# Merged row extremes, ln and exp for reciprocals, and projections moved into the column softmax, in a four-layer kernel on one Trainium2 core

## The chip, the core and the metric

The kernel runs on one NeuronCore of a Trainium2 chip. The metric is the device time of one execution in microseconds (us). The engines are PE (TensorE, with its weight loads shown as PEld), DVE (VectorE), ACT (ScalarE), POOL (GpSimd) and SP (SyncE, which issues the transfers).

## What is computed

Four layers on x of 2 x 2048 tokens with 128 features; each adds an attention and a feed-forward part of the normalised x. The change touches parts of three of them (cut):

```python
x = x + mamba(ln(x)) + mixture_of_32_experts(ln(x))                        # layer 0
x = x + linear_attention(ln(x)) + four_routed_experts(ln(x))               # layer 1: e = exp(..), cumulative sums over tokens
x = x + causal_attention(ln(x)) + ln(x) @ sign(weight).T                   # layer 2
x = x + embed_attention(ln(x)) + routed_dense_attention(ln(x))             # layer 3

# layer 2: 16 heads of 8 features, rotary; 6 dot, 4 hyperbolic, 6 cosine heads
outs = [sdpa(q[:, :6], k[:, :6], v[:, :6], 1 / sqrt(8)),
        hyp_attn(q[:, 6:10], k[:, 6:10], v[:, 6:10], curvature),           # scores 1 / (eps + arccosh(..))
        sdpa(qn[:, 10:], kn[:, 10:], v[:, 10:], sqrt(8))]                  # q and k normalised
# layer 3, embed attention: softmax over the QUERY axis
A = softmax(einsum('neax,nebx->neab', Q, K), axis=2); Out = einsum('neab,neax->neax', A, V)
# layer 3, routed: top 3 of 8 heads by sigmoid(x @ Ws), heads of 64
attn = softmax(q * 64 ** -0.5 @ k.T); proj = (attn @ v) @ Wo + bo; y = sum(proj * scores over heads)
```

The reshapes of the embed attention make 16 blocks of the sequence out of the 16 heads, so it has 32 "heads" of 2048 positions.

## The kernel before

x and xn (normalised) stay in SBUF with the 128 features in the partitions and the 4096 tokens in the free dimension, in f32. Every function opens a `Scope` for its tiles and semaphores and an `nc.Block` with one program for each engine. A block starts when the one before it has ended on all engines, so the kernel is a chain of stages, and inside a stage the engines run against each other by semaphores. T is 4096, S 2048, CH 512 columns, NT 32 tiles of 128 tokens, ST 16 tiles a batch, B 2 batches.

The stages that are touched, in their order:

- `cumulative_attention` (line 751): DVE alone scans e along the tokens, takes the reciprocal of the sums, multiplies e by it and by the keys, scans again, multiplies by the values and adds to x; two batches of 2048 columns.
- `route_softmax` (773), with `router_logits` (626): for each of 32 token tiles one f32 matmul of the tokens with the router and two matmuls of one contraction row that add the two biases, all into one bank; DVE copies the logits out.
- `head_inputs` (948): the rotated q and k of layer 2, in 16 steps of 512 tokens (q 8, k 8). In a step PE makes the projection and the turned projection and sums squares; DVE rotates; ACT squares and takes two square roots; DVE takes a reciprocal, forms the factor f, scales; ACT and DVE split the result into bf16 parts; SP stores them as q_stack and k_stack.
- `row_extremes` (1152), called twice, as dot_max and hyp_min: the greatest (or least) score of each row, for each of 6 dot heads and 4 hyperbolic heads in both batches. PE writes the scores of one row tile of up to 2048 columns, DVE reduces them to one column. `store_rows` brings the maxima of dot to DRAM as extra rows of the dot pass's q.
- `causal_pass` (1212), called as dot, cos and (with more work between) hypb: per pair of heads v and per step n (80 of them, the two batches in turn) PE makes two score tiles 128x512, ACT takes the exp of both, and PE weighs: P with v beside ones, into one bank that DVE collects four times per head pair. The score ring has three slots. The order was dot_max, dot, cos, hyp_min, hypb.
- In `causal_attention` (1340) the stage divide takes the reciprocal of all sums z, 128x4096, on DVE, then multiplies.
- `project_parts` (stage l3p) makes q and k of the embed attention in three bf16 parts and stores them in 96 transfers of 8 rows, in the layout (part, feature, head, block, token).
- `column_softmax_sums` (1580, stage cs): per head and token tile of keys t (16), PE makes two halves of 1024 scores, DVE takes the maximum of each half, ACT takes the exp with its sum, and with a lag of ten tiles PE adds the weighted exps into r_ps; every eighth tile DVE and ACT have small steps (`gaps`, `weights`) that bring the two halves to one maximum. SP loads q and k of the next heads in 24 transfers a head and stores r.
- `project_rows` (stage fp) and `project_values` (stage pv): q, k and v of the routed attention by f32 matmuls, copied out by ACT and DVE and stored to DRAM as qf, kf and vf, before `start_output` (1829, stage start), which transposes the routing weights and x and adds the biases to make the first output sums, and `dense_attention` (stage da), which loads qf, kf and vf.

Of the kernel before, what the change touches and what calls it, by code (L numbers as in the profile page):

```python
# [13 lines left out]
F32 = mybir.dt.float32  # L14
BF16 = mybir.dt.bfloat16
ALU = mybir.AluOpType
# [555 lines left out]
def build(nc, io):  # L572
    Scope.ended = []
    with ExitStack() as top:
# [39 lines left out]
        with Scope(nc, "l3w") as sc:  # L614
            wt = sc.sb("wt", [128, p.n])
            W = {k: p.view(wt, k) for k in p.at}
            load(nc, "load_l3", [(wt[:, :], io["pack_l3"])])
            norm(nc, "ln3", x, xn, C["ones"], C["eps5"])
            embed_attention(nc, x, xn, C, W, io)
            acc = sc.sb("acc", [128, NT, D])  # L620
            routed_attention(nc, x, xn, C, W, acc)
            store(nc, [(io["out"].rearrange("(t p) d -> p t d", p=128), acc[:, :, :])])
# [4 lines left out]
def router_logits(pe, ps, src, w, n, biases=None, ones=None):  # L627


    for t in range(NT):  # L630
        out = ps[:, t * n:(t + 1) * n]
        last = not biases
        mm = pe.matmul(out, src[:, t * 128:(t + 1) * 128], w, start=True, stop=last)
        for k, b in enumerate(biases or []):
            mm = pe.matmul(out, ones, b, start=False, stop=(k == len(biases) - 1))
    return mm
# [114 lines left out]
def cumulative_attention(nc, x, e, keys, values, one):  # L751

    with Scope(nc, "cumulative") as sc:
        sums = sc.sb("sums", [128, T])
        own, weighted = sc.sem("dve_step"), sc.sem("weighted")
        with nc.Block() as block:
            @block.vector
            def _(dve):
                steps = Steps(dve, own)
                ones = one.to_broadcast([128, S])  # L760
                for b in range(B):
                    at = slice(b * S, (b + 1) * S)
                    steps(dve.tensor_tensor_scan(sums[:, at], ones, e[:, at], 0.0, ALU.mult, ALU.add))
                    steps(dve.reciprocal(sums[:, at], sums[:, at]))
                    steps(dve.tensor_tensor(e[:, at], e[:, at], sums[:, at], ALU.mult))
                    steps(dve.tensor_tensor(e[:, at], e[:, at], keys[:, at], ALU.mult))
# [5 lines left out]
def route_softmax(nc, src, router, biases, ones_row, tri, w):  # L772

    with Scope(nc, "route1") as sc:
# [3 lines left out]
        ps = sc.ps("ps", [128, NT * NE1])  # L778
        own, logits_ready, shifted, exped = sc.sem("dve_step"), sc.sem("logits_ready"), sc.sem("shifted"), sc.sem("exped")
        with nc.Block() as block:  # L780
            @block.tensor
            def _(pe):
                router_logits(pe, ps, src, router, NE1, biases, ones_row).then_inc(logits_ready, 1)
# [7 lines left out]
            def _(dve):  # L791
                steps = Steps(dve, own)
                dve.wait_ge(logits_ready, 1)
                steps(dve.tensor_copy(logit[:, :, :].rearrange("p t e -> p (t e)"), ps[:, :]))
# [154 lines left out]
def head_inputs(nc, xn, W, cos, sin, jobs):  # L949
# [5 lines left out]
    names = ("projected", "rotated", "squared", "summed", "timed", "clipped", "rooted", "scaled", "high", "rested", "mid",  # L955
             "low", "t_high", "t_rested", "t_mid", "t_low", "stored", "dve_step")
    with Scope(nc, "hi") as sc:
        (projected, rotated, squared, summed, timed, clipped, rooted, scaled, high, rested, mid, low, t_high, t_rested, t_mid,
# [17 lines left out]
        with nc.Block() as block:  # L976
# [19 lines left out]
            def _(act):  # L996
                def square(n):
# [5 lines left out]
                def time_of(n):  # L1003
# [3 lines left out]
                    act.activation(time[:, n % 4, :], n_ps[:, n % 2, :], ACT.Sqrt, bias=W["inv_c"]).then_inc(timed, 1)  # L1007
# [20 lines left out]
            def _(dve):  # L1028
# [19 lines left out]
                def scale(n):  # L1048
# [4 lines left out]
                    steps(dve.reciprocal(f[:, n % 4, :], f[:, n % 4, :]))  # L1053
# [96 lines left out]


def row_extremes(nc, name, loads, rows, heads, m, op, mask, ident_b):

    with Scope(nc, name) as sc:
        q, k = sc.sb("q", [64 + rows, 2, S], BF16), sc.sb("k", [64 + rows, 2, S], BF16)
        mt = sc.sb("mt", [128, 2, ST])
        ps = sc.ps("ps", [128, 2, S])
        loaded = [sc.sem("loaded0"), sc.sem("loaded1")]  # L1160
        scored, reduced, kept, alone = sc.sem("scored"), sc.sem("reduced"), sc.sem("kept"), sc.sem("dve_waits")
        n_dma = [0]
        pairs = heads // 2
        with nc.Block() as block:
            @block.sync
            def _(sp):
                with sp.Fori(0, B) as b:
                    with sp.Fori(0, pairs) as hp:
                        for p in range(2):

                            sp.wait_ge(scored, ((b * pairs + hp) * 2 + (p + 1 - 2)) * ST + 2 * ST)
                            n_dma[0] = sum(loads(sp, q[o:o + rows, p, :], k[o:o + rows, p, :], hp * 2 + p, b, loaded[p])
                                           for o in (0, 64))

            @block.tensor
            def _(pe):
                pe.sem_inc(scored, 2 * ST)
                with pe.Fori(0, B * pairs) as hp:
                    for p in range(2):
                        pe.wait_ge(loaded[p], (hp + 1) * (16 * n_dma[0]))  # L1180
                        for i in range(ST):

                            pe.wait_ge(reduced, (hp * 2 + p) * ST + (i + 1))
                            n = (i + 1) * 128
                            for o in range(0, n, CH):
                                w = min(CH, n - o)
                                diagonal = o + w == n
                                half = slice(64 * (o // CH % 2), 64 * (o // CH % 2) + rows)
                                mm = pe.matmul(ps[:, i % 2, o:o + w], q[half, p, i * 128:(i + 1) * 128], k[half, p, o:o + w],
                                               start=True, stop=not diagonal)  # L1190
                                if diagonal:
                                    mm = pe.matmul(ps[:, i % 2, n - 128:n], ident_b, mask, start=False, stop=True)  # L1192
                            mm.then_inc(scored, 1)

            @block.vector
            def _(dve):
                dve.sem_inc(reduced, 2)
                with dve.Fori(0, B * pairs) as hp:
                    for p in range(2):
                        for i in range(ST):  # L1200
                            dve.wait_ge(scored, (hp * 2 + p) * ST + (i + 1 + 2 * ST))
                            n = (i + 1) * 128
                            dve.tensor_reduce(mt[:, p, i:i + 1], ps[:, i % 2, 0:n], AX.X, op).then_inc(reduced, 1)  # L1203
                        wait(dve, reduced, (hp * 2 + p) * ST + (ST + 2), alone)
                        dve.tensor_copy(m[:, bass.ds((hp * 2 + p) * ST, ST)], mt[:, p, :]).then_inc(kept, 1)
                        wait(dve, kept, hp * 2 + (p + 1), alone)

# [131 lines left out]

def causal_attention(nc, x, xn, C, W, io, ident_b, masks):  # L1340
    with Scope(nc, "l2") as sc:
# [28 lines left out]
        row_extremes(nc, "dot_max", dot_loads, 48, N_DOT, m, ALU.max, masks["neg_qk"], ident_b)  # L1370
# [1125 lines left out]
```

## Time and profile before

| | us |
|---|---|
| median of 3 runs | 7710.29 (7709.41 to 7713.49) |
| profiled execution, its own time | 7716.94 |
| its span in the trace | 7715.2 |

| stage | from | to | us |
|---|---|---|---|
| cumulative_attention | 1615 | 1678 | 63 |
| route_softmax, logits | 1678 | 1724 | 47 |
| head_inputs | 2135 | 2323 | 188 |
| dot_max, store_rows, dot, cos, hyp_min | 2335 | 3357 | 1022 |
| hypb | 3370 | 4323 | 953 |
| l2o divide | 4337 | 4367 | 30 |
| l3p | 4416 | 4529 | 113 |
| cs | 4541 | 5848 | 1307 |
| fp, pv | 5927 | 6029 | 102 |
| start | 6030 | 6091 | 61 |
| da | 6091 | 7706 | 1615 |

How to read it: each profile row names its line, engine, operation and tile, and in brackets how long the engine was idle before it and what ended that. The span of the trace is the profiled execution without what lies before its first and behind its last instruction. Over the span DVE is busy 68%, PE 69%, ACT 50% and POOL 19%, which says little, since the stages have different limits; the windows by stage say more. The granted clock is TensorE's, as a share of its full speed.

### The profile page before, as it was taken

The numbers are of one execution on the slowest core, as the hardware profiler recorded it, in microseconds if no ns is written. First come the engines' busy times: TensorE is split into PE (matmuls) and PEld (weight loads), VectorE is DVE, ScalarE is ACT, GpSimd is POOL, SyncE is SP. The second block draws the span as 40 slices with busy tenths as digits, with TensorE's granted clock in tenths as the row PEclk, the third lists the DMA queues.
The fourth block names the chain that finished last, engine by engine and source line by source line (L and its number), as shares of the span: only waits on it lengthen the run. The fifth ranks groups of instructions, "written<-read, shape, count | busy, mean of one in ns | idle before, by whom it ended". The sixth has DMA issues, their size and how long they took to land. (4 is left out here: it accounts for less than half of the span.)

```text
span 7715.2 us, 82833 instructions
## 1 busy us (share of the span) xinstructions
PE 5338.0 (69%) x23111; PEld 1825.7 (24%) x23111; DVE 5234.0 (68%) x5896; ACT 3855.8 (50%) x5302; POOL 1488.6 (19%) x695
## 2 busy tenths in 40 slices
PE   5466669959746777743233326666665799999999
PEld 2122234333211111100000101111112344444443
DVE  3688744453478400478888649999994388888887
ACT  4333222223430366349889539999993233333333
POOL 0244400000010000000000000000000177777776
PEclk7777789969865688655555669999998799999999
DMA  0000000000012111100000021110112211111110
GB/s 16 4 0 0 4 19 0 14 0 0 4 68 47 25 23 26 35 19 0 12 1 0 34 45 22 22 22 19 20 22 78 91 28 28 28 28 28 28 26 13
DMA packets 75941, 174.05 MB, mean 23 GB/s; under 512 B 38626, under 2 KB 46958, under 8 KB 67278
## 3 DMA queue, kind: packets, MB, share of 16 engines
q1 hardware_dynamic: 75614, 170.09, 9.3%
q8 instruction: 157, 2.57, 0.1%
q14 instruction: 170, 1.39, 0.1%
HBM read 118.80 MB, written 51.23 MB: 22 GB/s over the span
## 5 line engine op out<-in xcount | busy, mean ns | idle before, releaser
L1705 ACT ACTIVATE cs_E<-cs_s_ps,cs_neg 128x1024 f32<-128x1024 f32 x1024 | 1140.7, 1114 | 120.8 <-DVE cs_neg L1756 120.7
L1756 DVE TENSOR_REDUCE cs_neg<-cs_s_ps 128x1 f32<-128x1024 f32 x1024 | 1173.0, 1216 | 27.1 <-PE cs_s_ps L1667 17.3
L2024 ACT ACTIVATE da_P<-da_P 128x1024 f32<-128x1024 f32 x512 | 541.2, 1057 | 932.1 <-DVE da_P L2099 913.2
L2065 POOL TENSOR_TENSOR da_psum<-da_psum,da_P 128x1024 f32<-128x1024 f32 x384 | 905.5, 2358 | 365.4 <-ACT da_P L2024 331.5
L2082 DVE TENSOR_REDUCE da_mx<-da_s_ps 128x1 f32<-128x1024 f32 x512 | 623.9, 1220 | 198.5 <-PE da_s_ps L1948 198.4
L1667 PE MATMUL cs_s_ps<-cs_q,cs_k 64*128 64x512 bf16 x2048 | 405.6, 394 | 413.2 <-ACT cs_E L1705 394.0
L1289 PE MATMUL hypb_o_ps<-hypb_P,hypb_vq 128*32 128x512 f32 (+3 forms) x640 | 193.6, 933 | 607.6 <-DVEq L1503 404.3
L2099 DVE TENSOR_TENSOR da_P<-da_s_ps,da_lift 128x1024 f32<-128x1024 f32 x512 | 600.7, 1215 | 4.9 <-PE da_s_ps L1952 3.4
L2062 POOL TENSOR_TENSOR da_psum<-da_P 128x1024 f32<-128x1024 f32 x64 | 150.3, 2349 | 2346.7 <-ACT da_P L2024 2346.6
L1948 PE MATMUL da_s_ps<-da_k,da_q 64*128 64x512 f32 x2048 | 553.2, 618 | 22.5 <-DMA da_v<-vf 15.9
L1678 PE MATMUL cs_r_ps<-cs_E,cs_w 128*32 128x512 f32 x4096 | 549.1, 610 | 1.3 <-DVE cs_w L1739 1.3
L1962 PE MATMUL da_o_ps<-da_P,da_v 128*64 128x512 f32 x2048 | 495.9, 605 | 0.0
L1952 PE MATMUL da_s_ps<-da_q,da_k 64*128 64x512 f32 x2048 | 482.8, 590 | 0.0
L478 PE MATMUL scan_y_ps<-scan_hC,consts 128*128 128x512 f32 x512 | 347.5, 816 | 143.9 <-POOL scan_hC L514 142.0
L514 POOL TENSOR_TENSOR scan_hC<-scan_h,scan_c_sb 128x1024 f32<-128x1024 f32 x128 | 301.4, 2355 | 642.6 <-DVE scan_h L537 642.6
L1667 PEld LDWEIGHTS cs_s_ps<-cs_q,cs_k 64*128 64x128 bf16 x2048 | 98.2, 93 | 1003.2 <-ACT cs_E L1705 976.2
L500 ACT ACTIVATE scan_dA<-mamba_dts,mamba_wt 128x1024 f32 x128 | 147.1, 1150 | 341.5 <-DVE scan_h L537 332.7
L1203 DVE TENSOR_REDUCE dot_max_mt<-dot_max_ps 128x1 f32<-128x128 f32 (+3 forms) x192 | 236.0, 1285 | 55.7 <-PE dot_max_ps L1192 53.1
L1076 POOL TENSOR_TENSOR hi_t_rest<-hi_time,hi_t_parts 128x512 f32<-128x512 f32 x16 | 18.9, 1182 | 1319.5 <-ACT hi_t_parts L1016 1319.5
L1952 PEld LDWEIGHTS da_s_ps<-da_q,da_k 64*128 64x128 f32 x2048 | 197.8, 187 | 240.0 <-issue 225.6
L1319 ACT ACTIVATE cos_P<-cos_s_ps 128x1024 f32<-128x1024 f32 (+1 forms) x240 | 196.0, 937 | 87.8 <-PE cos_s_ps L1278 80.9
L1948 PEld LDWEIGHTS da_s_ps<-da_k,da_q 64*128 64x128 f32 x2048 | 175.7, 186 | 223.0 <-DVE da_mx L2082 123.9
(425 smaller groups left out, 8987.7 us busy)
## 6 DMA issues: line engine op xcount, KB each, us to landing
da_q<-qf SPq DMA_DIRECT2D x32, 512.0 KB, 7.0
da_k<-kf SPq DMA_DIRECT2D x32, 512.0 KB, 9.0
cs_q<-q_parts SPq DMA_DIRECT2D x384, 32.0 KB
cs_k<-k_parts SPq DMA_DIRECT2D x384, 32.0 KB
qf<-fp_out SPq DMA_DIRECT2D x4, 2048.0 KB, 6.3
kf<-fp_out SPq DMA_DIRECT2D x4, 2048.0 KB, 6.3
vf<-pv_V SPq DMA_DIRECT2D x32, 256.0 KB, 3.4
da_v<-vf SPq DMA_DIRECT2D x16, 512.0 KB, 11.4
```

Of the source, the lines that this page charges most:

```text
L478: mm = pe.matmul(y_ps[:, k, q * CH:(q + 1) * CH], ident, hC[:, k, q * CH:(q + 1) * CH], start=first, stop=last)
L1667: mm = pe.matmul(s_ps[:, seg.slot(u, RING, 2), c * CH:(c + 1) * CH], k[half, p, i * 128:(i + 1) * 128], q[half, p, at], start=True, stop=True)
L1678: mm = pe.matmul(r_ps[32 * a:32 * a + 32, t // ST % 2, :], weight, E[:, seg.slot(t, E_RING), a // 2, (a % 2) * CH:(a % 2 + 1) * CH], start ...
L1705: act.activation(E[:, seg.slot(t, E_RING), h, :], s_ps[:, seg.slot(u, RING, 2), :], ACT.Exp, bias=neg[:, g, j, h:h + 1], accum_out=z[:, g, ...
L1756: dve.tensor_reduce(neg[:, g, j, h:h + 1], s_ps[:, seg.slot(u, RING, 2), :], AX.X, ALU.max, negate=True).then_inc(maxed, 1)
L1948: mm = pe.matmul(s_ps[:, slot, c, :], q[half(c), p, tile * 128:(tile + 1) * 128], k[half(c), p, part * CH:(part + 1) * CH], start=True, st ...
L1952: mm = pe.matmul(s_ps[:, slot, c, :], k[half(c), p, kt * 128:(kt + 1) * 128], q[half(c), p, (quad % CPB) * CH:(quad % CPB + 1) * CH], star ...
L1962: mm = pe.matmul(o_ps[half(c), :], v[:, p, 2 * u + c, :], P[:, g % RING, c, :], start=(u == 0), stop=(u == UNITS - 1))
L2024: act.activation(P[:, g % RING, :, :], P[:, g % RING, :, :], ACT.Exp).then_inc(exped, 1)
L2065: pool.tensor_tensor(psum[:, :, :], psum[:, :, :], P[:, g % RING, :, :], ALU.add).then_inc(pooled, 1)
L2082: dve.tensor_reduce(mx[:, g // UNITS % 2, g % UNITS // 2, g % 2:g % 2 + 1], s_ps[:, slot, :, :].rearrange("p c n -> p (c n)"), AX.X, ALU.m ...
L2099: dve.tensor_tensor(P[:, g % RING, :, :], s_ps[:, slot, :, :], lift[:, quad % 2, :].unsqueeze(1).to_broadcast([128, 2, CH]), ALU.add).then ...
```

## The change

- `cumulative_attention`: ACT forms the reciprocal as exp(-ln(sums)) in 512-column pieces; DVE scans both batches first and multiplies e by the keys ahead of the division.
- `route_softmax`: each bias is spread over the partitions by one matmul, and DVE adds both to all logits.
- `head_inputs`: the square roots and the reciprocal become ln and exp on ACT.
- `row_extremes` is deleted. A new `paired_pass` does a causal pass and the extremes of other heads in one stage: cos carries dot's maxima, and then dot carries hyp's minima. `causal_pass` stays for hypb. Score ring two slots, extreme ring three banks, two extremes after each step n, all loops unrolled, loads double buffered.
- divide: ln and exp on ACT in place of the reciprocal.
- `project_parts` stores 128 rows x 4096 at once (6 transfers); `column_softmax_sums` reads that layout, in 24 transfers a head of 16 blocks of 128 tokens per row.
- `column_softmax_sums` also makes q, k and v of the routed attention for one token tile per head (at tiles 3, 8 and 13), copied by ACT and stored by SP; r_ps has one bank, and the collect moves from tile 12 to tile 9. `project_rows` and `project_values` are deleted.
- `start_output`: the next transposes go ahead of the sums, and ACT copies the sums.

```diff
 def cumulative_attention(nc, x, e, keys, values, one):
+                for c in range(NC):
+                    if c % CPB == 0:
+                        act.wait_ge(summed, c // CPB + 1)
+                    steps(act.activation(cols(inv, c), cols(sums, c), ACT.Ln))
+                    act.activation(cols(inv, c), cols(inv, c), ACT.Exp, scale=-1.0).then_inc(inverted, 1)
-                    steps(dve.reciprocal(sums[:, at], sums[:, at]))
...
 def head_inputs(...)
-                    act.activation(f[:, n % 4, :], f[:, n % 4, :], ACT.Sqrt).then_inc(rooted, 1)
+                    steps(act.activation(f[:, n % 4, :], f[:, n % 4, :], ACT.Ln))
+                    act.activation(f[:, n % 4, :], f[:, n % 4, :], ACT.Exp, scale=-0.5).then_inc(rooted, 1)
-                    steps(dve.reciprocal(f[:, n % 4, :], f[:, n % 4, :]))
...
+def paired_pass(nc, name, loads, rows, pairs, head0, values, o_dram, z_dram, mask_b, ident_b, ext):
+    SP_RING, P_RING, M_RING, PER_N = 2, 4, 3, 2
+    chunks = [(i, o, min(CH, (i + 1) * 128 - o)) for i in range(ST) for o in range(0, (i + 1) * 128, CH)]
...
+                    score(hp, 0)
+                    score(hp, 1)
+                    for n in range(0, nh, 2):
+                        if n + 2 < nh:
+                            score(hp, n + 2)
+                            score(hp, n + 3)
+                        for u in range(PER_N * n, min(PER_N * (n + 2), n_units[hp])):
+                            extreme(first_unit[hp] + u)
+                        weigh(hp, n)
+                        weigh(hp, n + 1)
...
+                for tile in (q[:, :, :, :], k[:, :, :, :], qm[:, :, :], km[:, :, :]):
+                    dve.memset(tile, 0.0).then_inc(cleared, 1)
...
+                    dve.wait_ge(m_scored, u + 1)
+                    dve.tensor_reduce(mu[:, x % 2, i, o // CH:o // CH + 1], m_ps[:, u % M_RING, 0:w], AX.X, ext["op"]).then_inc(reduced, 1)
...
 def column_softmax_sums(nc, qd, kd, r_dram, xn, side_weights, side_dram):
-                                sp.dma_start(dst[at, p, :], src[stack[slot], :, bass.ds(head, 1), :].rearrange("x e n -> x (e n)"))\
-                                  .then_inc(loaded[p], 16)
+                                sp.dma_start(dst[at, p, :].rearrange("x (c e t) -> x c e t", c=16, e=1),
+                                             src[stack[slot], :, :, bass.ds(head, 1), :]).then_inc(loaded[p], 16)
...
+                    if kind < 2:
+                        for j in range(4):
+                            mm = pe.matmul(side_ps[:, j * 128:(j + 1) * 128], side_weights[kind][:, j * 128:(j + 1) * 128], tile,
+                                           start=True, stop=True)
+                    else:
+                        mm = pe.matmul(side_ps[:, :], tile, side_weights[2], start=True, stop=True)
...
                         if seg.it is not None or t >= LAG:
                             add_up(seg, t - LAG)
+                        if t % ST in SIDE_AT:
+                            side(seg, t // ST, SIDE_AT.index(t % ST))
...
+                        if t % ST - 1 in SIDE_AT:
+                            act.wait_ge(side_made, seg.count(3, 3 * e + kind + 7))
+                            act.activation(side_sb[:, e % 2, kind, :], side_ps[:, :], ACT.Copy).then_inc(side_copied, 1)
```

## Rows read from the trace of the kernel before

**Rows 1.** Busy time by window: us, engines (instructions), granted clock, DMA share, GB/s
```profile
2335.00:2598.00 263.00, 182.48 (x672) 42.39 (x672) 238.40 (x206) 0.00 (x0) 0.00 (x0) 0.50 0.18 36
2606.00:2894.00 288.00, 218.03 (x1632) 57.82 (x1632) 8.30 (x12) 199.57 (x243) 4.09 (x8) 0.87 0.12 23
2894.00:3177.00 283.00, 221.22 (x1632) 57.77 (x1632) 8.31 (x12) 196.04 (x240) 3.99 (x7) 0.86 0.12 23
3177.00:3357.00 180.00, 121.60 (x448) 28.25 (x448) 159.03 (x137) 0.00 (x0) 0.00 (x0) 0.50 0.19 40
4541.00:5848.00 1307.00, 892.22 (x6144) 179.57 (x6144) 1246.47 (x1442) 1177.03 (x2112) 0.00 (x0) 0.98 0.10 21
5927.00:6029.00 102.00, 86.18 (x192) 37.65 (x192) 22.12 (x32) 38.23 (x64) 0.00 (x0) 0.94 0.62 247
```

**Rows 2.** Timeline of the cosine pass: start, us, engine, line, operation, idle before it
```profile
2946.30 1.06 PE L1289 MATMUL cos_o_ps<-cos_P,cos_vq 128*32 128x512 f32 x8
...
2950.79 17.63 ACT L1319 ACTIVATE cos_P<-cos_s_ps 128x1024 f32<-128x1024 f32 x19 [0.51 <-PE cos_s_ps L1274]
...
2962.93 0.61 PE L1274 MATMUL cos_s_ps<-cos_q,cos_k 48*128 48x512 bf16 x4
...
2963.47 1.36 PE L1289 MATMUL cos_o_ps<-cos_P,cos_vq 128*32 128x512 f32 x8
```

**Rows 3.** Timeline of the stage dot_max, DVE
```profile
2342.90 0.42 DVE L1203 TENSOR_REDUCE dot_max_mt<-dot_max_ps 128x1 f32<-128x256 f32 x1 [0.26 <-PE dot_max_ps L1192]
...
2343.55 0.56 DVE L1203 TENSOR_REDUCE dot_max_mt<-dot_max_ps 128x1 f32<-128x384 f32 x1 [0.23 <-PE dot_max_ps L1192]
```

**Rows 4.** Tile cs_q: durations least/median/greatest in ns, first and last start, shape
```profile
L1715 DVE MEMSET cs_q<- x1: 1765/1765/1765, 4540.9 to 4540.9; 128x2048 uint32 x1
```

**Rows 5.** Timeline of the routed attention, PE
```profile
6504.88 1.16 PE L1987 MATMUL da_x_ps<-l3w_wt,da_o_sb 128*128 x8
```

**Rows 6.** Timeline of the column softmax; last, by line: busy, mean ns, idle before
```profile
4901.12 6.88 DVE L1756 TENSOR_REDUCE cs_neg<-cs_s_ps 128x1 f32<-128x1024 f32 x6
...
4906.09 0.39 PE L1667 MATMUL cs_s_ps<-cs_q,cs_k 64*128 64x512 bf16 x2
...
L1756 DVE TENSOR_REDUCE cs_neg<-cs_s_ps 128x1 f32<-128x1024 f32 x1024 | 1173.0, 1216 | 27.1 <-PE cs_s_ps L1667 17.3 <-issue 9.7
```

**Rows 7.** Timeline of SP's queue in l3p
```profile
4478.82 47.67 SPq L2219 DMA_DIRECT2D k_parts<-l3p_parts  x48
```

**Rows 8.** DMAs of line 145: ns least/median/greatest
```profile
L145 SPq DMA_DIRECT2D l3a_r<-r x16: 302/2089/2805, 5849.9 to 5875.6; - x16
```

**Rows 9.** Timeline of SP's queue in head_inputs
```profile
2300.62 9.09 SPq L1091 DMA_DIRECT2D k_stack<-hi_parts  x6
```

**Rows 10.** By line: ns least/median/greatest; L1053: busy us, mean ns, idle before
```profile
L764 DVE RECIPROCAL cumulative_sums<-cumulative_sums x2: 12953/12953/12953, 1619.5 to 1650.6; 128x2048 f32<-128x2048 f32 x2
...
L1053 DVE RECIPROCAL hi_f<-hi_f 128x512 f32<-128x512 f32 x16 | 53.6, 3348 | 0.3
...
L1392 DVE RECIPROCAL l2o_z<-l2o_z x1: 25753/25753/25753, 4336.5 to 4336.5; 128x4096 f32<-128x4096 f32 x1
```

**Rows 11.** Timeline of one step of head_inputs
```profile
2207.47 0.63 ACT L1001 ACTIVATE hi_sq<-hi_a 128x512 f32<-128x512 f32 x1 [6.50 <-DVE hi_a L1039]
...
2211.72 1.82 PE L984 MATMUL hi_t_ps<-xn,l2w_wt 128*128 128x512 f32 x2
...
2215.61 0.68 DVE L1037 TENSOR_TENSOR hi_turned<-hi_t_ps,l2p_sin 128x512 f32<-128x512 f32 x1
...
2217.78 0.63 ACT L1001 ACTIVATE hi_sq<-hi_a 128x512 f32<-128x512 f32 x1 [6.51 <-DVE hi_a L1039]
```

**Rows 12.** Timeline of the router's logits
```profile
1723.35 0.92 PEld L635 LDWEIGHTS route_ps<-l_wt 1*128 1x128 f32 x4
...
1724.40 0.29 DVE L794 COPY route_logit<-route_ps 128x128 f32<-128x128 f32 x1 [47.12 <-PE route_ps L635]
```

**Rows 13.** Timeline of start_output, PE
```profile
6038.92 0.80 PE L1850 MATMUL start_a_ps<-consts,x 128*128 128x128 f32 x2 [0.77 <-DVE start_sT L1860]
```

More of the change, by code:

```diff
@@ L618, in build, with router_logits @@
             norm(nc, "ln3", x, xn, C["ones"], C["eps5"])
-            embed_attention(nc, x, xn, C, W, io)
+            qf = nc.dram_tensor("qf", (NH3 * DH3, T), F32).ap()
+            kf = nc.dram_tensor("kf", (NH3 * DH3, T), F32).ap()
+            vf = nc.dram_tensor("vf", (NH3, 128, NT, DH3), F32).ap()
+            embed_attention(nc, x, xn, C, W, io, qf, kf, vf)
             acc = sc.sb("acc", [128, NT, D])
-            routed_attention(nc, x, xn, C, W, acc)
+            routed_attention(nc, x, xn, C, W, qf, kf, vf, acc)
             store(nc, [(io["out"].rearrange("(t p) d -> p t d", p=128), acc[:, :, :])])
-def router_logits(pe, ps, src, w, n, biases=None, ones=None):
+def router_logits(pe, ps, src, w, n):
     for t in range(NT):
[L631 to L635, printed above, removed]
+        mm = pe.matmul(ps[:, t * n:(t + 1) * n], src[:, t * 128:(t + 1) * 128], w, start=True, stop=True)
     return mm
@@ L792, in _ @@
                 steps = Steps(dve, own)
+                dve.wait_ge(biases_ready, 1)
+                steps(dve.tensor_copy(b_sb[:, :, :], b_ps[:, :, :]))
                 dve.wait_ge(logits_ready, 1)
-                steps(dve.tensor_copy(logit[:, :, :].rearrange("p t e -> p (t e)"), ps[:, :]))
+                logits = ps[:, :].rearrange("p (t e) -> p t e", e=NE1)
+                for k in range(len(biases)):
+                    spread = b_sb[:, k, :].unsqueeze(1).to_broadcast([128, NT, NE1])
+                    steps(dve.tensor_tensor(logit[:, :, :], logit[:, :, :] if k else logits, spread, ALU.add))
                 top_mask(dve, steps, logit[:, :, :], sel[:, :, :], 2, NE1, tri, gt[:, :, :, :], eq[:, :, :, :], rank[:, :, :])
@@ L996, in _ @@
             def _(act):
+                act.preload_act_table_set("natural_log_exp_and_others")
+                steps = Steps(act, act_step)
                 def square(n):
@@ L1149, in load_stacks @@
     return 2
[L1152 to L1206, printed above, removed]
@@ L1368, in dot_loads, with cos_loads, pairs_of @@
             return load_stacks(sp, q, k, qd, kd, head, b, sem)
-        row_extremes(nc, "dot_max", dot_loads, 48, N_DOT, m, ALU.max, masks["neg_qk"], ident_b)
-        store_rows(nc, "dot_m", m[:, :], B * N_DOT * ST, m_dot, ident_b, True)
+        def cos_loads(sp, q, k, head, b, sem):
+            return load_stacks(sp, q, k, qd, kd, head + (N_DOT + N_HYP), b, sem)
+        def pairs_of(hp):
+            return [(b, hp * 2 + v) for v in range(2) for b in range(B)]
+        paired_pass(nc, "cos", cos_loads, 48, (HEADS - N_DOT - N_HYP) // 2, N_DOT + N_HYP, values, o_dram, z_dram, masks["neg_kq"], ident_b,
+                    dict(items=[pairs_of(hp) for hp in range(N_DOT // 2)], loads=dot_loads, rows=48, heads=N_DOT, m=m, op=ALU.max,
+                         mask=masks["neg_qk"], none=-3e38))
+        store_rows(nc, "dot_rows", m[:, :], B * N_DOT * ST, m_dot, ident_b, True)
         m_rows = m_dot.rearrange("q (b h i) t -> q b h (i t)", b=B, h=N_DOT)
@@ L1711, in _ @@
                 segments(act, emit)
+            @block.gpsimd
+            def _(pool):
+                with pool.Fori(0, NHD // 2) as it:
+                    for p in range(2):
+                        wait(pool, side_made, it * 6 + (3 * p + 3), pool_waits)
+                        pool.tensor_copy(side_x[:, p, :], xn[:, bass.ds(it * 256 + p * 128, 128)]).then_inc(side_staged, 1)
             @block.vector
@@ L1838, in _, with turn @@
             def _(pe):
-                for q in range(NT // 4):
+                def turn(q):
                     if q >= 2:
@@ L1844, in _ @@
                     mm.then_inc(turned, 1)
+                turn(0)
+                for q in range(NT // 4):
+                    if q + 1 < NT // 4:
+                        turn(q + 1)
+                    if q >= 2:
+                        pe.wait_ge(copied[q % 2], q // 2)
                     pe.wait_ge(turned_sb, q + 1)
-                    if q >= 2:
-                        pe.wait_ge(copied, q - 1)
                     for t in range(4):
```

344 lines of the change are left out of this document (228 added, 116 removed).

## The prediction

> **What bounds the kernel now.** I read the busy times by window first, for the six stages that the change touches most [rows 1]. Stages run one after another, so a stage's time is its own. In the two extreme stages (the first and fourth window) ACT is idle and DVE is busy 238 of 263 and 159 of 180 us; in the two softmax passes (second and third) DVE is nearly idle, and PE with 218 to 221 and ACT with 196 to 200 of about 285 us share the bound. Each half has free what the other needs. In the column softmax (fifth window) DVE is busy 1246 and ACT 1177 of 1307 us: DVE sets the pace, and PE is busy 892. The sixth window is the projections for the routed attention, a stage of PE and stores. In the cosine pass's timeline two steps n are four score matmuls, after which PE's next begin 0.54 us later, and eight weighing records in 1.06 us; ACT makes 19 exps in 17.63 us, 0.93 each [rows 2]. At ACT's rate a head pair is 80 × 0.93 = 74 us and three are 223; the pass took 283, so some 20 a pair go to loads that nothing hides.
>
> **Merged extremes.** What goes: 263 + 288 + 283 + 180 = 1014 us [rows 1]. What comes: two passes of three head pairs; the cosine pass carries twelve dot maxima, the dot pass eight hyperbolic minima, four per head pair, so five pairs have items and dot's third has none. An item is 40 reduces of at most 512 columns (mean 435). A reduce of 256 columns takes 0.42 us and one of 384 takes 0.56 [rows 3]: 1.09 ns a column more, so 0.61 for 435. Per two steps n: PE 0.54 scores + 1.06 weighing + 4 × 0.135 extremes (a quarter of four scores) = 2.14; ACT 2 × 0.93 = 1.86; DVE 4 × 0.61 = 2.44. These don't quite overlap: with three extreme banks the fourth reduce of a step needs the first done, and PE stands in weighing and scores between. Round that ring: last chunk visible 0.25 (as the waits of [rows 3]) + weighing 1.06 + scores 0.54 + next chunk visible 0.25 + its reduce 0.66 = 2.75 us. A head pair has 28 full steps at 2.75, 12 diagonal ones at about 2.4, four collects (0.7) and four item ends (0.5): 77 + 29 + 2.8 + 2 = 110. Five make 550. Dot's third pair goes at ACT's rate with its loads made ahead, 75. Each pass first clears its tiles on DVE, twice what one 128x2048 takes (1.77 us) for q and k and once for qm and km, 10.6 us [rows 4], then waits for the first pair's loads, of which I put 12.5 on the path (the 20 above, less what is issued while the tiles are cleared): 46 for both; two ends with their last stores, an estimate, 11. Sum 550 + 75 + 46 + 11 = 682, **−332**. From below: DVE alone, at 0.54 a chunk if the fixed part is hidden back to back (an estimate), 4 × 40 × 0.54 and the collects, 92 a pair, −422. From above: 130 a pair, −232. I take 110, because the ring's pieces are rows.
>
> **Projections into the column softmax.** The sixth window goes: **−102** [rows 1]. Per head (32 of them) PE gets eight 128-column f32 matmuls and one of 512, ACT three copies 128x512, at tiles 3, 8 and 13; SP three stores more; POOL a copy that nobody queues behind. Four such matmuls of 128 columns take 1.16 us [rows 5], one of 512 takes 86.2/96 = 0.90 (the sixth window's matmuls), so PE adds some 3.1 us a head, and ACT 3 × 0.63 = 1.9 (a 128x512 op, [rows 11]). What hides them: DVE's maxima follow each other at 1.147 us (six in 6.88), and PE's scores are ready 0.37 us ahead of the maximum that reads them (ready 4906.09 + 0.39, read 4901.12 + 5 × 1.147); over the stage the maxima wait only 27.1 us [rows 6]. After DVE's gap and weight steps the scores are some way further ahead. A side step of about 1.0 delays scores by up to 0.7 more than that slack, an ACT copy the exp that frees a bank. Three of them: 2.1 us a head, and 0.2 for the collect that now waits for sums just made (one bank instead of two). 32 × 2.3 = 74. From below all is hidden (the gap steps give slack back), from above nothing is: 3.1 + 1.9 + 0.6 = 5.6, 179. The loads: 24 a head as before, now 128 runs of 256 bytes each instead of 8 of 4 KB. Nearest rows: a store of 256 such runs takes 0.99 us (48 in 47.67), a load of 256 runs of 512 bytes 2.09 [rows 7, 8]; so 0.5 to 1.05 us for 128, 12 to 25 a head, under its 1307/32 = 40.8: only the first load is on the path, +8 (+2 to +16). Together **+82**, range +20 to +195.
>
> A rule speaks against these loads. The trace moves 256-byte runs at 48 × 64 KB in 47.67 us, 64 GB/s, and 512-byte runs at 128 KB in 2.09, 63 GB/s: the smaller run isn't dearer by the byte [rows 7, 8]. The Trainium skill, "DMA: Bandwidth & Descriptors", section "Specifications", wants at least 512 bytes a transfer for line rate, and below that a read-modify-write. By that rule, at twice the time for a byte, the 24 loads take up to 50 us a head in place of 25, and the stage is bound by them; the stores' row doesn't bear that out. The case is D below, where its price comes from rows.
>
> **Parts stores.** l3p stores 96 times 64 KB of 8 rows, 0.99 us each: 95 us of a stage of 113, with 16 us before the first store and 2 after the last [rows 7]. Six stores of 1 MB are issued at 1.5 us each (six in 9.09, same size and type) [rows 9] and the last lands, an estimate, 14 us after (4 to 23): stage 113 → 16 + 9 + 14 = 39, **−74** (−65 to −84).
>
> **Reciprocals.** cumulative_attention: two of 12.95 us go [rows 10]; ACT's ln and exp in 512-column pieces (0.63 each) run beside DVE's second scan and product, 9 us against 11: **−26**. l2o: 25.75 goes, two ACT ops of 128x4096 come on the same chain [rows 10]; eight 512s at 0.63 [rows 11] would be 5.0, and at the 0.30 that the second 512 of a 1024 adds (0.93, [rows 2]) 2.7; the middle, 3.9 each: **−18** (−16 to −20). head_inputs, 16 steps of 10.31 us: DVE's reciprocal (53.6 us over the stage's 16, 3.35 each) goes, ACT gets two more ops; the scaled factor then comes some 2.7 us earlier, and the next to be late is PE's turned projection, which ends 6.07 into the step (2213.54 − 2207.47); from there to the next square there are three DVE ops, 2.17 us (2215.61 to 2217.78): 8.24. 16 × 2.07 = 33, less the ends: **−31** [rows 11]. At best 7.66 a step (PE at the higher clock; it is at half here), −38; if ln and exp lengthen more, −25.
>
> **The rest.** route_softmax: 32 tiles in 47.1 us, 1.47 each, of which the weight loads of the two biases fill 0.92; without them some 0.53 each [rows 12]: 32 × 0.94 = 30, plus two DVE adds hidden by nothing (0.6) and one copy less: **−30**. start_output: seven waits of 0.77 go [rows 13]: **−5**. One DVE scaling more: **+1**.
>
> Sum: −332 − 102 + 82 − 74 − 26 − 18 − 31 − 30 − 5 + 1 = **−535**. The profiled execution took 7716.9 (span 7715.2); the median of the runs is 7710.3, 6.6 less. 7716.9 − 535 − 6.6 = 7175.
>
> **Rivals.** (A) The passes are bound by DVE alone, 92 a pair, because the ring's pieces overlap better than I add them. For it: reduces back to back cost less than single ones; against: PE's order is fixed. 5 × 18 = 90 less: 7085. (B) PE falls to the lower clock or engines take turns in the merged passes. For it: the extreme stages run at a granted 0.50 [rows 1]; against: the softmax passes, with PE busy 0.76 of the time, had 0.86 to 0.87, and the merged ones keep PE as busy. PE's 1.84 in the ring doubled gives some 156 a pair: +230, 7405. (C) Nothing of the side work hides in the column softmax: 195 instead of 82: 7288. For it: the slack of 0.37 is less than any side step. (D) Slower than before: the column softmax becomes bound by SP's transfers, 24 × 128 + 2048 = 5120 packets a head. At the rate of the stores' row (3.9 ns) that is 20 us, at the load's row (8.2 ns) 42, level with DVE's head. It decides from 43 us on, and to eat the whole gain a head must take 40.8 + (535 + 82 + 15)/32 = 60.5 us, 11.8 ns a packet; at 12.6 ns a head takes 64.5, +758 in place of +82: 7851. Against it: no row is dearer than 8.2.
>
> **How the numbers follow.** Forecast 55% (7130 to 7235), A 18%, C 10%, B 13%, D 2%, the rest between. Range: A's time and the low bounds of the small terms at the low end, C's and 130 a pair at the high end: 7070 to 7300; B and D stay out. What a measurement of this kernel can tell from no change is about 0.2%, 15 us. Only D and a gross form of B and C together reach there: faster 0.96, same 0.01, slower 0.03.
>
> **What would show it.** In the profile after: each paired pass with items some 110 us a pair, DVE busy some 85% of it, idle ended by PE's extreme matmuls (A: DVE near 100%; B: granted clock 0.5); column softmax 1370 to 1400 with the maxima's idle time up from 27 to some 100 us and ended by PE's scores (D: ended by DMA); 24 loads at 0.5 to 1.05 us each; l3p 39 us; head_inputs steps of 8.25 ended by PE's turned projection; stages fp and pv gone. The forecast is wrong if the merged passes aren't near 110 a pair, or if the side steps cost far from 2 us a head.

## The result and the profile after

| | before | changed | |
|---|---|---|---|
| median, us | 7711.03 (7709.41 to 7713.49, 4 runs) | 7345.22 (7339.35 to 7357.31, 4 runs) | ratio 0.953, 95% interval 0.951 to 0.954 |
| profiled execution, us | 7716.94 | 7357.31 | |

The change saves 366 us where 535 were forecast: 7345 against 7175, and above the range's 7300. Stage by stage, each from its first instruction to the first of the next stage touched, in the two profiles:

| stage | before | after | measured | forecast |
|---|---|---|---|---|
| cumulative_attention and router logits | 109.4 | 51.2 | −58 | −56 |
| head_inputs with the projection of v | 197.0 | 183.5 | −13.5 | −31 |
| extremes and passes, store_rows, hyp's rows | 1035.9 | 817.9 | −218 | −332 |
| l2o | 94.8 | 76.4 | −18 | −18 |
| l3p | 111.8 | 32.1 | −80 | −74 |
| column softmax | 1309.0 | 1427.2 | +118 | +82 |
| load_r to start_output, with fp and pv | 180.7 | 79.9 | −101 | −102 |
| start_output | 60.6 | 51.9 | −9 | −5 |
| routed attention | 1614.9 | 1627.6 | +13 | 0 |

The spans differ by 360: what lies ahead of cumulative_attention, which nobody touched, took 7 us longer in this profile. Four stages make the miss: the passes (114), the column softmax (36), head_inputs (17) and the routed attention (13); the other rows came out some 11 us better than forecast.

The windows of the changed stages, to be read against [rows 1] (columns as there; the two passes, then the column softmax):

```profile
2271.00:2711.00 440.00, 350.26 (x2310) 102.86 (x2310) 284.62 (x516) 203.69 (x240) 5.39 (x8) 0.87 0.20 37
2711.00:3089.00 378.00, 294.11 (x2083) 85.44 (x2083) 197.24 (x356) 204.21 (x247) 5.43 (x8) 0.90 0.18 37
4159.00:5585.00 1426.00, 1028.38 (x6720) 250.53 (x6720) 1266.92 (x1442) 1216.04 (x2208) 9.46 (x32) 0.93 0.28 37
```

In the first, DVE is busy 285 of 440 us and PE 350: neither is full. The forecast wanted DVE at 85%; it is at 65. In the column softmax, busy time rises by 20 us on DVE and the stage by 118, so most of the loss is waiting, at a granted clock of 0.93 where it was 0.98. DVE's maxima wait 125.7 us there, 116.5 of them for PE's scores, where they waited 27.1 [rows 6] (by line):

```profile
L1950 DVE TENSOR_REDUCE cs_neg<-cs_s_ps 128x1 f32<-128x1024 f32 x1024 | 1188.6, 1218 | 125.7 <-PE cs_s_ps L1830 116.5 <-issue 3.5
```

A pair of steps of the cosine pass in the changed kernel (timeline; start, us, engine, line):

```profile
2350.21 0.61 PE L1394 MATMUL cos_s_ps<-cos_q,cos_k 64*128 64x512 bf16 x4
...
2350.65 0.38 PE L1420 MATMUL cos_m_ps<-cos_km,cos_qm 64*128 64x512 bf16 x2
...
2351.07 2.22 DVE L1461 TENSOR_REDUCE cos_mu<-cos_m_ps 128x1 f32<-128x512 f32 x4 [0.83 <-PE cos_m_ps L1420]
...
2351.81 0.39 PE L1420 MATMUL cos_m_ps<-cos_km,cos_qm 64*128 64x512 bf16 x1 [0.30 <-DVE cos_mu L1461]
2352.13 1.06 PE L1408 MATMUL cos_o_ps<-cos_P,cos_vq 128*32 128x512 f32 x8
2353.13 0.61 PE L1394 MATMUL cos_s_ps<-cos_q,cos_k 64*128 64x512 bf16 x4
```

This is the ring of the prediction: scores at 2350.21, first chunk at 2350.65, its reduce from 2351.07, the fourth chunk only when that reduce is done (2351.81), then the weighing, then the next scores at 2353.13. DVE had been idle for 0.83 us when its first chunk came. The length is 2.92, not 2.75. The first chunk is seen 0.42 us after PE takes it up, not 0.25; the other pieces are 0.32 from the last chunk to the weighing (0.25 said), 1.00 for the weighing (1.06), 0.44 for the scores (0.54) and 0.74 from the first reduce to the fourth chunk (0.66). A pair on the diagonal is longer still; these are the first scores of four such pairs in a row, and one mask:

```profile
2328.45 0.39 PE L1394 MATMUL cos_s_ps<-cos_q,cos_k 64*128 64x512 bf16 x2
2328.77 0.28 PE L1398 MATMUL cos_s_ps<-l2w_masks,ident_b 128*128 128x128 bf16 x2
...
2332.07 0.34 PE L1394 MATMUL cos_s_ps<-cos_q,cos_k 64*128 64x384 bf16 x2
...
2335.64 0.28 PE L1394 MATMUL cos_s_ps<-cos_q,cos_k 64*128 64x256 bf16 x2
...
2338.95 0.23 PE L1394 MATMUL cos_s_ps<-cos_q,cos_k 64*128 64x128 bf16 x2
```

3.62, 3.57, 3.31, and 2.92 to the next: 13.4 for four, where the prediction had 2.4 each. The masks stand between the scores, 0.22 us for the two of a step, and the scores of the two steps no longer follow each other directly: in the first of the four, the first chunk comes 1.08 us after the first score (2328.45 to 2329.53), not 0.44. Chunks that end on the diagonal have a mask too.

head_inputs, one step (timeline):

```profile
2153.32 1.28 POOL L1104 TENSOR_TENSOR hi_t_rest<-hi_time,hi_t_parts 128x512 f32<-128x512 f32 x1 [6.80 <-ACT hi_t_parts L1045]
2153.41 1.92 PE L1008 MATMUL hi_t_ps<-xn,l2w_wt 128*128 128x512 f32 x2
2153.50 1.65 DVE L1089 TENSOR_TENSOR hi_rest<-hi_a,hi_parts 128x512 f32<-128x512 f32 x1
...
2154.56 1.60 POOL L1108 TENSOR_TENSOR hi_t_parts<-hi_t_rest,hi_t_parts 128x512 bf16<-128x512 f32 x1
2155.07 1.64 DVE L1093 TENSOR_TENSOR hi_parts<-hi_rest,hi_parts 128x512 bf16<-128x512 f32 x1
```

DVE's two subtractions take 1.65 and 1.64 us. In the kernel before the same two took 0.68 and 0.69, as most of what DVE did while POOL ran was the long reciprocal. Each now ends some 0.55 us behind a POOL operation, as if it had begun when that ended.

The column softmax, where a head's last sums are collected (timeline from tile 9 on):

```profile
4942.19 0.69 DVE L1940 COPY cs_r_sb<-cs_r_ps 128x512 f32<-128x512 f32 x1
...
4943.03 1.06 PE L1841 MATMUL cs_r_ps<-cs_E,cs_w 128*32 128x512 f32 x8
...
4945.31 0.39 PE L1830 MATMUL cs_s_ps<-cs_q,cs_k 64*128 64x512 bf16 x2 [1.22 <-ACT cs_E L1884]
...
4946.89 0.39 PE L1830 MATMUL cs_s_ps<-cs_q,cs_k 64*128 64x512 bf16 x2 [1.19 <-ACT cs_E L1884]
4947.21 1.41 PE L1841 MATMUL cs_r_ps<-cs_E,cs_w 128*32 128x512 f32 x8
...
4949.21 2.36 DVE L1950 TENSOR_REDUCE cs_neg<-cs_s_ps 128x1 f32<-128x1024 f32 x2 [0.66 <-PE cs_s_ps L1830]
```

The granted clock there, by window (columns as in [rows 1]):

```profile
4944.00:4947.50 3.50, 1.09 (x12) 0.35 (x12) 3.50 (x5) 3.45 (x6) 0.00 (x0) 1.00 0.01 2
4947.50:4951.50 4.00, 4.00 (x22) 0.50 (x14) 3.34 (x3) 3.66 (x8) 0.00 (x0) 0.57 0.00 0
```

DVE does its weight steps and the collect one after the other at tile 9; the next exps come late, PE has little to do for 3.5 us (busy 1.09), and the granted clock falls to 0.5 of full speed, the 1.2 GHz level, for some 4 us, in which the maxima wait 0.66 for scores. The stage has 30 stretches at the lower level, the one in which it begins among them, for 32 heads; the kernel before had five.

l3p does what was forecast: three stores at a time, issued in 1.8 us each group, the second at the stage's end.

### The profile page after: what moved, and what is told of

Read it like the earlier page. It is cut to its first block and busy times, and to the rows that moved or that the text cites. A ratio compares the mean times of both kernels' runs of the same rounds, so it can differ in the third digit from the quotient of the medians.

```text
span 7355.2 us, 82138 instructions
## 1 busy us (share of the span) xinstructions
PE 5250.9 (71%) x23371; PEld 1830.1 (25%) x23371; DVE 5228.6 (71%) x6330; ACT 3903.9 (53%) x5386; POOL 1509.5 (21%) x727
## 5 line engine op out<-in xcount | busy, mean ns | idle before, releaser
L1950 DVE TENSOR_REDUCE cs_neg<-cs_s_ps 128x1 f32<-128x1024 f32 x1024 | 1188.6, 1218 | 125.7 <-PE cs_s_ps L1830 116.5
L1841 PE MATMUL cs_r_ps<-cs_E,cs_w 128*32 128x512 f32 x4096 | 583.5, 645 | 1.7 <-DVE cs_w L1933 1.7
L1461 DVE TENSOR_REDUCE cos_mu<-cos_m_ps 128x1 f32<-128x512 f32 (+1 forms) x480 | 262.3, 605 | 138.2 <-PE cos_m_ps L1420 93.2
L1449 ACT ACTIVATE dot_P<-dot_s_ps 128x1024 f32<-128x1024 f32 (+1 forms) x240 | 202.2, 894 | 181.1 <-PE dot_s_ps L1398 121.5
```

The lines of the kernel that those rows point to most:

```text
L1449: act.activation(P[:, n % P_RING, :, lo:CH], s_ps[:, n % SP_RING, :, lo:CH], ACT.Exp).then_inc(exped, 1)
L1841: mm = pe.matmul(r_ps[32 * a:32 * a + 32, :], weight, E[:, seg.slot(t, E_RING), a // 2, (a % 2) * CH:(a % 2 + 1) * CH], start=(i == 0), st ...
L1950: dve.tensor_reduce(neg[:, g, j, h:h + 1], s_ps[:, seg.slot(u, RING, 2), :], AX.X, ALU.max, negate=True).then_inc(maxed, 1)
```

## The experiments

Each edits the changed kernel and, but for the last, was run once, beside the kernel before on its chip (7708.7 or 7710.8). Stage times are read as in the table above. They vary where the code is the same: the passes take 809 to 818 us in the six kernels that share them, the column softmax 1420 to 1427 in the five that share it.

**Order of the merged passes, one chunk after each step.**

```diff
-                        if n + 2 < nh:
-                            score(hp, n + 2)
-                            score(hp, n + 3)
-                        for u in range(PER_N * n, min(PER_N * (n + 2), n_units[hp])):
-                            extreme(first_unit[hp] + u)
-                        weigh(hp, n)
-                        weigh(hp, n + 1)
+                        units = list(range(PER_N * n, min(PER_N * (n + 2), n_units[hp])))
+                        for step, at in ((score, n + 2), (score, n + 3), (weigh, n), (weigh, n + 1)):
+                            if at < nh:
+                                step(hp, at)
+                            if units:
+                                extreme(first_unit[hp] + units.pop(0))
```

> One edit to the changed kernel: in the merged passes PE issues one extreme chunk after each of its two scores and two weighings, in place of four chunks in a row before the weighings. Ring theory: a full pair of steps (2.95 us in the profile after) is last chunk 0.3, weighing 1.0, scores 0.53, first chunk visible 0.42, its reduce 0.7, all in turn, while DVE's four reduces are only some 2.3. Then the pair of steps falls to 2.4 to 2.5, the head pairs with items from 130 to some 105, and the kernel by 100 to 140 us. Rival, DVE's reduces set the pace: no change over 15 us. Rival, the granted clock's falls at the ends of head pairs cost the most: a gain under 40 us.

Measured: 7414.2; the passes take 889 us in place of 818. None of the three foresaw a loss. The timeline of this kernel says why:

```profile
2642.67 1.05 PE L1408 MATMUL cos_o_ps<-cos_P,cos_vq 128*32 128x512 f32 x4
2643.66 0.39 PE L1420 MATMUL cos_m_ps<-cos_km,cos_qm 64*128 64x512 bf16 x1
2643.97 1.05 PE L1408 MATMUL cos_o_ps<-cos_P,cos_vq 128*32 128x512 f32 x4
```

Four weighing records alone take 1.05 us, as long as eight in a row (1.06 above). Two steps n write four different groups of 32 columns of the array, and these run at once when nothing stands between them. The edit broke that up and gave PE some 1 us more for each pair of steps; PE is busy 430 of 478 us in the first pass. The Trainium skill, "TensorEngine Tiling (Array Packing)", section "Key Properties", says that tiles work independently and can multiply in parallel; these rows agree. What falls is the edit, not the ring: the run doesn't test the ring, because it made PE the bound.

**Two extreme banks in place of three.**

```diff
-    SP_RING, P_RING, M_RING, PER_N = 2, 4, 3, 2
+    SP_RING, P_RING, M_RING, PER_N = 2, 4, 2, 2
```

> One number of the changed kernel: the ring of extreme banks of the merged passes has two banks in place of three. Ring theory: the fourth chunk now waits for the second reduce of its own group in place of the first, so a pair of steps gets one reduce longer, 2.95 to 3.5, and the passes 85 to 115 us longer over five head pairs of 40. Rival, DVE's reduces or the clock set the pace: the passes change by less than 30 us.

Measured: 7483.33; the passes take 949 us, 131 more. More than the 85 to 115 of the ring theory, and far from the 30 of its rivals: one reduce more in the ring is paid for in every pair of steps. In the timeline of the cosine pass, where the granted clock is 1.00, a full pair of steps takes 3.40 us on average in place of 2.93 and a diagonal one 3.76 in place of 3.37, which makes some 18 us for a head pair of 40 and 88 for five (an estimate). The other 43 weren't separated; the granted clock fell too, to 0.82 in the first pass from 0.87 and to 0.85 in the second from 0.90.

**Two chunks before the weighings and two behind.**

```diff
-                        for u in range(PER_N * n, min(PER_N * (n + 2), n_units[hp])):
+                        units = range(PER_N * n, min(PER_N * (n + 2), n_units[hp]))
+                        for u in units[:2]:
                             extreme(first_unit[hp] + u)
                         weigh(hp, n)
                         weigh(hp, n + 1)
+                        for u in units[2:]:
+                            extreme(first_unit[hp] + u)
```

> The changed kernel with two extreme chunks before the two weighings of a pair of steps and two behind them, the weighings themselves side by side. Theory: eight weighing records in a row take 1.06 us because their four column groups run at once, and four alone take as long (1.05), which is what the order of one chunk after each step lost; and four chunks in a row leave DVE without work while PE weighs and scores. With two and two both are kept: PE some 2.2 us a pair of steps, DVE 2.3, so 2.4 to 2.5 in place of 2.95, and the two passes 90 to 120 us shorter than 818. Rival, the ring of three banks and its waits set the pace in any order: within 25 us of 818. Rival, DVE's reduces do: the same.

Measured: 7250.89; the passes take 728 us, 90 less than in the changed kernel and 81 less than in the fastest of the six. A pair of steps from its timeline:

```profile
2341.36 0.60 PE L1394 MATMUL cos_s_ps<-cos_q,cos_k 64*128 64x512 bf16 x4
...
2341.80 0.64 PE L1420 MATMUL cos_m_ps<-cos_km,cos_qm 64*128 64x512 bf16 x2
2342.37 1.07 PE L1408 MATMUL cos_o_ps<-cos_P,cos_vq 128*32 128x512 f32 x8
2343.36 0.39 PE L1420 MATMUL cos_m_ps<-cos_km,cos_qm 64*128 64x512 bf16 x2
...
2343.84 0.60 PE L1394 MATMUL cos_s_ps<-cos_q,cos_k 64*128 64x512 bf16 x4
```

2.48 us in place of 2.92 (on average of the cosine pass's full pairs at a granted 1.00, 2.55 in place of 2.93), with the same instructions, banks and data. With the run of two banks, this shows that the order of PE's work round the ring set the pace, and not DVE's reduces.

**The projections in stages of their own again**, r_ps with two banks, the collect at tile 12; only the loads of short runs stay.

```diff
-                        if t % ST in SIDE_AT:
-                            side(seg, t // ST, SIDE_AT.index(t % ST))
...
-                                if t % ST == LAG - 1 and h == 0 and (seg.it is not None or t >= ST):
+                                if t % ST == LAG + 2 and h == 0 and (seg.it is not None or t >= ST):
...
+        project_rows(nc, "fp", xn, ...)
+        project_values(nc, xn, W["FWv"], vd)
```

> The changed kernel without the projections in the column softmax: two stages make them as before, r_ps has two banks again and the collect is back at tile 12; only the loads of 256-byte runs stay new in that stage. Theory: the loads cost only the first of them: column softmax 1309 + 6 to 16 us, and the kernel within 15 us of the changed one (112 less there, 102 more in the two stages). Rival, the loads of short runs slow the stage itself: column softmax over 1345.

Measured: 7346.85, the changed kernel's time; column softmax 1320.5. So moving the projections gained nothing: 107 us more in the column softmax for 98.5 less outside (79.9 in place of 178.4). With the loads alone changed the stage is 11.5 us longer, as forecast in size but not for the forecast reason: the first score comes 17.9 us after the stage's start, 17.5 before. The trace has four stalls of PE instead, 3.0 to 3.4 us each, in which PE waited for nothing that the profile shows (timeline, the first of them):

```profile
4485.76 1.03 PE L1813 MATMUL cs_s_ps<-cs_q,cs_k 64*128 64x512 bf16 x4 [3.07 <-issue]
```

The changed kernel's stage has no such stall on PE, so what the loads cost there isn't shown. Their price in DMA time is (windows of the stage's middle; the kernel before, then this one; columns as in [rows 1]):

```profile
4581.00:5839.00 1258.00, 873.47 (x6044) 175.65 (x6048) 1220.60 (x1419) 1156.75 (x2077) 0.00 (x0) 0.99 0.10 20
```
```profile
4191.00:5461.00 1270.00, 883.06 (x6048) 176.64 (x6052) 1221.54 (x1419) 1157.34 (x2077) 0.00 (x0) 0.98 0.22 20
```

At the same 20 GB/s the DMA share is 0.22 in place of 0.10: a byte takes about twice the DMA time, far from bounding the stage.

**The same with one bank and the collect at tile 9.**

```diff
-        s_ps, r_ps = sc.ps("s_ps", [128, RING, HALF]), sc.ps("r_ps", [128, 2, CH])
+        s_ps, r_ps = sc.ps("s_ps", [128, RING, HALF]), sc.ps("r_ps", [128, CH])
...
-                                if t % ST == LAG + 2 and h == 0 and (seg.it is not None or t >= ST):
+                                if t % ST == LAG - 1 and h == 0 and (seg.it is not None or t >= ST):
```

> The kernel with the projections in stages of their own, but r_ps with one bank and the collect at tile 9. Theory: the collect beside the weight steps at tile 9 leaves PE without sums to add for some 3 us in a head, the granted clock falls there, and this alone costs 1 us a head: column softmax 1345 to 1365 against 1320.5 with two banks. Rival, the bank costs nothing without the side steps: 1320 to 1328.

Measured: 7367.83; column softmax 1338.7, so the bank and the place of the collect alone cost 18 us, less than the 25 to 45 expected and more than nothing. The granted clock of the stage's middle is 0.96 here and 0.98 with two banks, with 22 stretches at the lower level for 7.

**The middle side step at tile 9; then the first at tile 1 as well.**

```diff
-        SIDE_AT = (3, 8, 13)
+        SIDE_AT = (3, 9, 13)
```

> One number of the changed kernel: the middle side step of the column softmax stands at tile 9 in place of 8. Theory: once a head DVE's weight steps and the collect come together at tile 9, the next maxima come late, PE has only scores to make for 3 us, and the granted clock falls to 0.50 for some 4 us; a side step in that gap costs nothing and keeps the clock up. Column softmax from 1427 to 1375 to 1410 us and its mean clock from 0.94 to 0.97 or more. Rival, the loss is PE's side time behind which the scores wait, wherever it stands: 1420 to 1435.

Measured: 7314.24; column softmax 1395.9, and the granted clock of its middle rises from 0.94 to 0.98. The step now stands in the gap, and the stretches at the lower level are 11 in place of 30. How much of the 31 us is the clock, and how much the step's own time that the gap hides, isn't separated.

```diff
-        SIDE_AT = (3, 8, 13)
+        SIDE_AT = (1, 9, 13)
```

> The changed kernel with the side steps at tiles 1, 9 and 13. Theory: after DVE's weight steps at tiles 1 and 9 the scores are furthest ahead of the maxima, so a side step there is hidden: column softmax 1375 to 1392 against 1395.9 with tiles 3, 9 and 13. Rival, only the gap at tile 9 has room: 1393 to 1400.

Measured: 7301.21; column softmax 1374.9, with 5 such stretches. Together the two places give back 52 of the 118 us.

**The time parts' subtractions on DVE.** POOL's two operations of head_inputs, in the same order behind DVE's own.

```diff
+                    dve.tensor_tensor(t_rest[:, n % 4, :], time[:, n % 4, :], part(t_parts, n, 0), ALU.subtract).then_inc(t_rested, 1)
...
-            @block.gpsimd
-            def _(pool):
-                def rests(n):
```

> The changed kernel with the two subtractions of the time parts in head_inputs on DVE in place of POOL. Theory: DVE's two subtractions of two SBUF operands (0.69 us each before) take 1.65 because POOL's run at the same time and hold what both need; without POOL's they take 0.69 again and DVE gets two more of 0.69: a step 9.63 - 1.92 + 1.44 = 9.15, the stage some 8 us shorter. Rival, the stretch comes from ACT's longer work or something else: DVE has 1.4 us more a step, the stage 15 to 23 us longer.

Measured: 7312.58. head_inputs takes 171.5 in place of 183.5 with four subtractions on DVE, all short (timeline):

```profile
2163.20 0.68 DVE L1089 TENSOR_TENSOR hi_rest<-hi_a,hi_parts 128x512 f32<-128x512 f32 x1
2163.80 0.68 DVE L1093 TENSOR_TENSOR hi_t_rest<-hi_time,hi_t_parts 128x512 f32<-128x512 f32 x1
```

So POOL's operations had stretched DVE's. The stage is 12 us shorter where the theory had 8, as the four follow each other at 0.60 us, not 0.69. Unlooked for, the routed attention is back at 1613.3 as well; below.

**The three that helped, together**: two and two, side steps at 1, 9 and 13, subtractions on DVE.

> The changed kernel with the three edits that helped: two extreme chunks before and two behind the weighings, side steps at tiles 1, 9 and 13, and the time parts' subtractions on DVE. Theory: the three lie in different stages, so they add: 818 to 728 in the passes, 1427 to 1375 in the column softmax, 183.5 to 171.5 in head_inputs, 154 us less than the changed kernel's 7345: 7185 to 7200, and some 14 less still if the routed attention's small product da_w meets POOL as rarely as with the subtractions on DVE alone. Rival, the granted clock gives part of it back in the column softmax or the passes: 7215 to 7260.

Measured: 7178.89 (7172.27 to 7184.15, 5 runs) against 7715.89, ratio 0.930 (0.929 to 0.932): faster than both kernels, 166 us below the changed one. Passes 728, column softmax 1374, head_inputs 172.7, routed attention 1613.0: the gains add. That it comes near the forecast's 7175 confirms nothing, since it is another kernel.

## Why the prediction was wrong

- **The sign and most terms held.** The reciprocals of cumulative_attention and l2o, the router's biases, l3p's stores and the two stages that went came within 6 us each.
- **Merged extremes, −218 for −332: the mechanism was right, two terms of its sum were mis-sized and one was left out.** Starts (48 for 46) and dot's third pair (74 for 75) were as said; the five pairs with items took 132 each, not 110. Full pairs of steps: 24 of 2.92 in place of 28 of 2.75, since "next chunk visible 0.25" is 0.42 and the reduce 0.74. Pairs on the diagonal: 16, of 3.36 on average, in place of "12 diagonal ones at about 2.4", because I counted their fewer columns and left out the masks that PE adds to scores and to chunks. 24 × 2.92 + 16 × 3.36 = 124, where the prediction had 77 + 29 = 106. The rest of the 132 holds the collects and stretches of low clock where head pairs begin, which the prediction put at nothing. The first eight pairs of steps, four on the diagonal and four full, took 34.1 us in the first head pair and 26.1 to 32.6 in the others with items, where 2.92 and 3.36 make 25.1: some 5 us a head pair, an estimate that no run tested (timeline, the first score of the cosine pass; the eight end at 2328.45 above; then windows of the cosine pass in the changed kernel, where its first and its third pair begin):

```profile
2294.34 0.61 PE L1394 MATMUL cos_s_ps<-cos_q,cos_k 64*128 64x512 bf16 x2 [25.07 <-DMA cos_k<-k_stack]
```
```profile
2310.00:2330.00 20.00, 18.88 (x91) 4.25 (x90) 11.36 (x22) 8.66 (x9) 0.00 (x0) 0.59 0.04 6
...
2570.00:2590.00 20.00, 19.01 (x91) 4.40 (x91) 10.85 (x19) 8.52 (x10) 0.00 (x0) 0.52 0.00 1
```

  My upper bound of 130 a pair was below what came.
- **Rival A (DVE alone) and rival B (156 a pair) were both wrong.** DVE is at 65%, and the clock was 0.87 and 0.90. The two-and-two order comes near the forecast, not A: its head pairs with items begin 113 to 115 us apart, where 110 were forecast and A had 92.
- **Column softmax, +118 for +82.** By differences of runs: loads 11.5 (8 said, but see the stalls above), bank and collect 18 (6 said: "0.2 for the collect"), side steps 89 (67 said). That scores come late to the maxima was right. The step that failed is the price of delay alone: I counted how long scores come late, and not that a stretch with little for PE lowers its clock, which the 30 stretches for 5 show. Where a side step stood was worth 52 us. Rival C's 195 was too much, and rival D's loads were never near bounding the stage: PE waited for a load before the first head only, and the DMA share is 0.28. Still, by DMA time a byte of the new loads is about twice as dear as one of the old (0.22 for 0.10). The prediction's rows, 256-byte against 512-byte runs, couldn't show that: they are times that a transfer holds SP's queue, which is 0.28 us in the median here.
- **head_inputs, −13.5 for −31.** "The next to be late is PE's turned projection" was wrong: PE is done at 2155.33 and DVE begins to use it at 2156.63, because its two subtractions were stretched by 0.96 each. PE itself came as said, 6.17 us into the step (6.07 said); without the stretch DVE would have been there first. I had read their durations from a step in which a long reciprocal lay beside POOL's work.
- **The range.** Its upper end took in C or 130 a pair, but not both together; here 132 a pair came with a part of C.

## What to carry to other kernels

When work of one stage is put into another, draw the order of the engine that serves both, and look for the longest chain through its ring: half of the extremes behind the weighings gave 81 to 90 us with the same instructions. Put added matmuls where that engine would idle, since here the idle stretch cost its clock too. And look at what runs beside an operation in the trace before taking its duration for a new place.

## What the runs showed of the hardware

- In these rows a DVE operation with two SBUF operands that begins while a POOL operation reads SBUF ends only behind it. In head_inputs a 0.69 us subtraction took 1.65. In the routed attention of the changed kernel a product of 128x4 (timeline):

```profile
7323.86 2.35 POOL L2271 TENSOR_TENSOR da_psum<-da_psum,da_P 128x1024 f32<-128x1024 f32 x1 [0.17 <-POOL da_psum L2268]
7324.46 1.77 DVE L2313 TENSOR_TENSOR da_w<-da_rz,l3f_s 128x4 f32<-128x4 f32 x1 [0.15 <-DVE da_rz L2310]
```

  It ends with POOL's, 0.02 us behind it. Over the stage that product (64 of them) was busy 14.7 us before and 29.1 after (by line, before, then after):

```profile
L2107 DVE TENSOR_TENSOR da_w<-da_rz,l3f_s 128x4 f32<-128x4 f32 x64 | 14.7, 229 | 14.2 <-DVE da_rz L2104 13.2
```
```profile
L2313 DVE TENSOR_TENSOR da_w<-da_rz,l3f_s 128x4 f32<-128x4 f32 x64 | 29.1, 455 | 16.3 <-DVE da_rz L2310 15.3
```

  Over all eleven profiles this busy time and the stage go together: 14.6 or 14.7 with 1613 to 1615 us, 29 with 1624 to 1630, 33 with 1634. The Trainium skill, "SBUF — State Buffer", section "SBUF: two separate sides", says that VectorE and GpSimd hold a shared pair of ports for a whole instruction when VectorE reads two SBUF operands; these rows agree. Why the two meet more often in some kernels than in others, with the routed attention's own code unchanged, stays open.
- Eight weighing records on four column groups take 1.06 us in a row; four take 1.05 alone.
- After 3.5 us in which PE was busy 1.09 us the granted clock was at 0.5, the 1.2 GHz level, for some 4 us (0.57 in the window above).
